# Logits from three products of split factors, with one logits tile and reductions in place of folds

## The edit

The logits' weights and the pooled tile are each split into a rounded f32r part and the rest (`wah`, `wal`, `ph`, `pl`), and the logits are three f32r products of these, accumulated. The weights are split once, ahead of the steps, by ScalarE and GpSimd; the pooled tile is split in each step, by a copy on ScalarE and a subtraction on VectorE. The logits tile `tl` and the pooled tiles have one buffer each, not two, with the waits set to match. The four folds of the maximum and the four of the sum become one `tensor_reduce` each. The probabilities' buffer `ag` that combine reads stays double.

```diff
-SM = 12
+SM = 6
...
-        wa = sb("wa", [P, 2, NA])
+        wah = sb("wah", [P, 2, NA], F32R)
+        wal = sb("wal", [P, 2, NA], F32R)
...
-        tl = sb("tl", [P, 2, NA])
-        half = sb("half", [P, 4, NF])
-        quart = sb("quart", [P, 2, NF])
+        tl = sb("tl", [P, NA])
         one = sb("one", [P, 3, NF])
         slab = sb("slab", [P, 2, 2, 2 * C])
...
-        pooled = sb("pooled", [P, 2, 2, P])
+        ph = sb("ph", [P, 2, P], F32R)
+        pl = sb("pl", [P, 2, P], F32R)
+        pooled = sb("pooled", [P, 2, P])
...
-        avgm = half[:].rearrange("p q f -> p (q f)")[:, 0:P]
+        avgm = one[:].rearrange("p q f -> p (q f)")[:, 0:P]
+        wat = y3[:].rearrange("p k a j r -> p (k a j r)")[:, 0:2 * NA].rearrange("p (a f) -> p a f", a=2)
...
-            sp.dma_start(wa[:], attn_wt.rearrange("(a p) f -> p a f", p=P)).then_inc(s_w, 16)
+            sp.dma_start(wat, attn_wt.rearrange("(a p) f -> p a f", p=P)).then_inc(s_w3, 16)
...
-                sp.dma_start(dst, tl[:, k]).then_inc(s_as, 16)
+                sp.dma_start(dst, tl[:]).then_inc(s_as, 16)
...
-            nc.gpsimd.memset(tlf[:, 0:2 * NS], 0.0).then_inc(s_zero, 1)
+            nc.gpsimd.memset(vtf[:, 0:2 * NS], 0.0).then_inc(s_zero, 1)
+            pool.wait_ge(s_wah, 1)
+            nc.gpsimd.tensor_tensor(wal[:], wat, wah[:].bitcast(F32), ALU.subtract).then_inc(s_wal, 1)
+            pool.wait_ge(s_wal, 1)
...
             def logits(t):
-                k = ring(t, 2)
-                wait(pe, s_pu, lin(t, 1, 1))
+                wait(pe, s_pl, lin(t, 1, 1))
                 wait(pe, s_sm, lin(t, SM, 1 - SM))
                 for n in range(2):
-                    for a in range(2):
-                        last = nc.tensor.matmul(psl[:, n, 0:NA // 2], pooled[:, k, a],
-                                                wa[:, a, n * (NA // 2):(n + 1) * (NA // 2)],
-                                                start=(a == 0), stop=(a == 1))
+                    terms = [(p_part, w_part, a) for a in range(2)
+                             for p_part, w_part in ((pl, wah), (ph, wal), (ph, wah))]
+                    for m, (p_part, w_part, a) in enumerate(terms):
+                        last = nc.tensor.matmul(psl[:, n, 0:NA // 2], p_part[:, a],
+                                                w_part[:, a, n * (NA // 2):(n + 1) * (NA // 2)],
+                                                start=(m == 0), stop=(m == len(terms) - 1))
                 last.then_inc(s_l, 1)
...
+            act.wait_ge(s_w3, 16)
+            nc.scalar.activation(wah[:], wat, ACT.Copy).then_inc(s_wah, 1)
...
             def exp(t):
                 k = ring(t, 2)
-                wait(act, s_sm, lin(t, SM, 6))
-                nc.scalar.activation(tl[:, k], tl[:, k], ACT.Exp, scale=SCALE).then_inc(s_exp, 1)
+                wait(act, s_sm, lin(t, SM, 3))
+                nc.scalar.activation(tl[:], tl[:], ACT.Exp, scale=SCALE).then_inc(s_exp, 1)
 
             def pool_out(t):
-                k, b = ring(t, 2), image(t)
+                b = image(t)
                 wait(act, s_um, lin(t, 1, 1))
-                wait(act, s_l, lin(t, 1, -1))
+                wait(act, s_l, lin(t, 1))
+                wait(act, s_pl, lin(t, 1))
                 for a in range(2):
-                    last = nc.scalar.activation(pooled[:, k, a], psx[:, a * P:(a + 1) * P], ACT.Identity,
+                    last = nc.scalar.activation(pooled[:, a], psx[:, a * P:(a + 1) * P], ACT.Identity,
                                                 scale=pscale[:, b, a:a + 1], bias=pbias[:, b, a:a + 1])
                 last.then_inc(s_pu, 1)
+                wait(act, s_pu, lin(t, 1, 1))
+                nc.scalar.activation(ph[:], pooled[:], ACT.Copy).then_inc(s_ph, 1)
 
...
+            def pooled_lo(t):
+                wait(dve, s_ph, lin(t, 1, 1))
+                nc.vector.tensor_tensor(pl[:], pooled[:], ph[:].bitcast(F32), ALU.subtract).then_inc(s_pl, 1)
+
             def softmax_in(t):
                 k = ring(t, 2)
-                lg = tl[:, k].rearrange("p (q f) -> p q f", q=Q)
+                lg = tl[:].rearrange("p (q f) -> p q f", q=Q)
                 wait(dve, s_l, lin(t, 1, 1))
-                wait(dve, s_as, lin(t, 16, -16))
-                nc.vector.tensor_tensor(tl[:, k].rearrange("p (a f) -> p a f", a=2), psl[:, :, 0:NA // 2],
+                wait(dve, s_as, lin(t, 16))
+                nc.vector.tensor_tensor(tl[:].rearrange("p (a f) -> p a f", a=2), psl[:, :, 0:NA // 2],
                                         ab[:].rearrange("p (a f) -> p a f", a=2), ALU.add).then_inc(s_sm, 1)
                 dve.wait_ge(s_sm, lin(t, SM, 1))
-                nc.vector.tensor_tensor(half[:], lg[:, 0:4], lg[:, 4:8], ALU.max).then_inc(s_sm, 1)
+                nc.vector.tensor_reduce(one[:, 0], lg.rearrange("p q f -> p f q"), AX.X, ALU.max).then_inc(s_sm, 1)
                 dve.wait_ge(s_sm, lin(t, SM, 2))
-                nc.vector.tensor_tensor(quart[:], half[:, 0:2], half[:, 2:4], ALU.max).then_inc(s_sm, 1)
-                dve.wait_ge(s_sm, lin(t, SM, 3))
-                nc.vector.tensor_tensor(one[:, 0], quart[:, 0], quart[:, 1], ALU.max).then_inc(s_sm, 1)
+                nc.vector.tensor_tensor(lg, lg, over_q(one[:, 0]), ALU.subtract).then_inc(s_sm, 1)
+
+            def softmax_out(t):
+                k = ring(t, 2)
+                e = tl[:].rearrange("p (q f) -> p q f", q=Q)
+                wait(dve, s_exp, lin(t, 1, 1))
+                nc.vector.tensor_reduce(one[:, 1], e.rearrange("p q f -> p f q"), AX.X, ALU.add).then_inc(s_sm, 1)
                 dve.wait_ge(s_sm, lin(t, SM, 4))
-                nc.vector.tensor_tensor(one[:, 1], one[:, 0], lg[:, 8], ALU.max).then_inc(s_sm, 1)
+                nc.vector.reciprocal(one[:, 2], one[:, 1]).then_inc(s_sm, 1)
                 dve.wait_ge(s_sm, lin(t, SM, 5))
-                nc.vector.tensor_tensor(lg, lg, over_q(one[:, 1]), ALU.subtract).then_inc(s_sm, 1)
-
-            def softmax_out(t):
-                k = ring(t, 2)
-                e = tl[:, k].rearrange("p (q f) -> p q f", q=Q)
-                wait(dve, s_exp, lin(t, 1, 1))
-                nc.vector.tensor_tensor(half[:], e[:, 0:4], e[:, 4:8], ALU.add).then_inc(s_sm, 1)
-                dve.wait_ge(s_sm, lin(t, SM, 7))
-                nc.vector.tensor_tensor(quart[:], half[:, 0:2], half[:, 2:4], ALU.add).then_inc(s_sm, 1)
-                dve.wait_ge(s_sm, lin(t, SM, 8))
-                nc.vector.tensor_tensor(one[:, 0], quart[:, 0], quart[:, 1], ALU.add).then_inc(s_sm, 1)
-                dve.wait_ge(s_sm, lin(t, SM, 9))
-                nc.vector.tensor_tensor(one[:, 1], one[:, 0], e[:, 8], ALU.add).then_inc(s_sm, 1)
-                dve.wait_ge(s_sm, lin(t, SM, 10))
-                nc.vector.reciprocal(one[:, 2], one[:, 1]).then_inc(s_sm, 1)
-                dve.wait_ge(s_sm, lin(t, SM, 11))
                 nc.vector.tensor_tensor(e, e, over_q(one[:, 2]), ALU.mult).then_inc(s_sm, 1)
 
...
                     softmax_out(t + 3)
+                if present(t + 4):
+                    pooled_lo(t + 4)
```

More of the change, by code:

```diff
@@ L9 @@
 ACT = mybir.ActivationFunctionType
+AX = mybir.AxisListType
 B, H, W, C = 2, 256, 256, 256
@@ L32 @@
 KJ_AT = (1, 2, 0)
-W_DMAS = 6
+W_DMAS = 5
 ZEROED = 7
@@ L152, in build @@
         NS = B * (C + 1)
-        tlf = tl[:].rearrange("p k f -> p (k f)")
-        mean_c, rstd_c = (tlf[:, n * NS:(n + 1) * NS].rearrange("p (b c) -> p b c", b=B) for n in range(2))
+        vtf = vtok[:, 2].rearrange("p q c -> p (q c)")
+        mean_c, rstd_c = (vtf[:, n * NS:(n + 1) * NS].rearrange("p (b c) -> p b c", b=B) for n in range(2))
         psv = ps("psv", [P, 2, 512])
@@ L168, in build @@
         s_wl = sem("s_conv_weights_lo")
+        s_w3 = sem("s_logit_weights")
+        s_wah = sem("s_logit_weights_hi")
+        s_wal = sem("s_logit_weights_lo")
         s_zero = sem("s_zeroed")
@@ L190, in build @@
         s_pu = sem("s_pooled_evacuated")
+        s_ph = sem("s_pooled_hi")
+        s_pl = sem("s_pooled_lo")
         s_l = sem("s_logits")
@@ L674, in softmax_in @@
                 dve.wait_ge(s_sm, lin(t, SM, 2))
-                nc.vector.tensor_tensor(quart[:], half[:, 0:2], half[:, 2:4], ALU.max).then_inc(s_sm, 1)
-                dve.wait_ge(s_sm, lin(t, SM, 3))
-                nc.vector.tensor_tensor(one[:, 0], quart[:, 0], quart[:, 1], ALU.max).then_inc(s_sm, 1)
-                dve.wait_ge(s_sm, lin(t, SM, 4))
-                nc.vector.tensor_tensor(one[:, 1], one[:, 0], lg[:, 8], ALU.max).then_inc(s_sm, 1)
-                dve.wait_ge(s_sm, lin(t, SM, 5))
@@ L695, in softmax_out @@
+                dve.wait_ge(s_sm, lin(t, SM, 4))
                 nc.vector.reciprocal(one[:, 2], one[:, 1]).then_inc(s_sm, 1)
-                dve.wait_ge(s_sm, lin(t, SM, 11))
+                dve.wait_ge(s_sm, lin(t, SM, 5))
                 nc.vector.tensor_tensor(e, e, over_q(one[:, 2]), ALU.mult).then_inc(s_sm, 1)
```

## The program it belongs to

```python
pooled = xb.reshape(B, C, h, s, w, s).mean(axis=(3, 5))        # 2x2 means, 128x128 places
a = pooled_tokens @ attn_w.T + attn_b                           # 256 -> 648 logits a place
a = softmax(a.reshape(B, h*w, heads, 9, 9).transpose(0,2,1,3,4) * scale, axis=-1)
v = einsum('blpi,poi->blpo', cols, Wp)                          # 9 products 256x256 a place
o = einsum('bnlpq,bnlqd->bnlpd', a, v)                          # 8 heads of 32
y = fold(o, (H, W), 3, 1, 2)                                    # overlapping windows summed
y = y @ proj_w.T + proj_b
return x + y
```

## The kernel as it stood

| | |
|---|---|
| time, median of 3 (lowest to highest) | 4827.65 us (4823.2 to 4829.28) |
| the profiled execution: time, span | 4829.09 us, 4827.5 us |
| granted TensorE clock, mean over the span | 0.997 of full speed |
| busy: PE, PEld, DVE, ACT, POOL | 89%, 74%, 87%, 34%, 50% |
| DMA engines, mean busy tenths of a slice, past the statistics | 8 |
| logits' matmuls, L452 | 2048 instructions, 602.8 us busy |
| folds to the maximum, mean ns (L673, L675, L677, L679) | 468, 313, 233, 241 |
| folds to the sum, mean ns (L687, L689, L691, L693) | 1206, 1643, 235, 233 |
| passes over 648 elements, mean ns (L670, L681, L697) | 821, 833, 833 |

### One profiled run, no edit

The page is one execution under the profiler, slowest core; times in us unless marked ns, Lnnn a source line. Parts: engine busy times, 40 slices in busy tenths (PEclk is TensorE's granted clock), DMA queues, the critical chain, the costliest instruction groups (busy, mean ns, idle before and its releaser), DMA issues.

```text
span 4827.5 us, 149590 instructions
## 1 busy us (share of the span) xinstructions
PE 4295.0 (89%) x56848; PEld 3586.0 (74%) x56848; DVE 4199.2 (87%) x6996; ACT 1629.6 (34%) x3334; POOL 2392.1 (50%) x1807
## 2 busy tenths in 40 slices
PE   0001999999999999999999999999999999999998
PEld 0001788888888888888888888888888888888886
DVE  7988788888888998888898888889888888888995
ACT  0000333333333333333333333333333333333332
POOL 0001455555555555555555555555555555555553
PEclk9999999999999999999999999999999999999999
DMA  9794888888888888888888888888888888888885
GB/s 362 304 356 180 231 245 240 241 241 240 243 241 234 243 240 240 241 244 238 242 240 242 237 240 243 237 240 242 240 242 236 241 240 241 240 246 235 242 241 170
DMA packets 1000848, 1180.41 MB, mean 245 GB/s; under 512 B 416580, under 2 KB 863944, under 8 KB 995784
## 3 DMA queue, kind: packets, MB, share of 16 engines
q1 hardware_dynamic: 715400, 607.59, 42.1%
q0 software_dynamic: 110656, 402.70, 25.4%
q10 hardware_dynamic: 174080, 160.50, 14.5%
HBM read 627.02 MB, written 220.18 MB: 175 GB/s over the span
## 4 chain that ended last, share of the span: by engine, by line
PE 77%; DVE 13%; DMA 5%; issue 4%; ACT 1%; DVEq 0%; SPq 0%; ACTq 0%; POOL 0%
PE psv L426 30%; PE psc L468 19%; PE psp L479 16%; PE psl L452 10%; DMA agvg<-in_x 4%; DVE xl L662 3%; DVE y L713 2%; DVE res L612 2%; PE psx L488 1%; DVE slab L612 1%; DVE tl L681 1%; DVE tl L670 1%; DVE res L721 1%; DVE slab L619 1%; ACT vtok L558 0%
## 5 line engine op out<-in xcount | busy, mean ns | idle before, releaser
L426 PE MATMUL psv<-wvh,xl 128*128 128x256 f32 (+1 forms) x3072 | 1158.5, 377 | 24.8 <-ACT vtok L558 23.3
L468 PE MATMUL psc<-agvg 126*32 126x78 f32 x40960 | 1115.0, 252 | 37.0 <-issue 20.1
L468 PEld LDWEIGHTS psc<-agvg 126*32 126x32 f32 x40960 | 987.8, 112 | 193.9 <-issue 117.1
L369 POOL TENSOR_TENSOR res<-res,pb 128x1024 f32<-128x1024 f32 (+1 forms) x256 | 637.9, 2492 | 879.8 <-DVE res L721 871.1
L426 PE MATMUL psv<-wvh,xh 128*128 128x256 f32 (+1 forms) x3072 | 1037.3, 338 | 0.0
L426 PE MATMUL psv<-wvl,xh 128*128 128x256 f32 (+1 forms) x3072 | 1037.0, 338 | 0.0
L479 PE MATMUL psp<-wp,y 128*128 128x256 f32 x4096 | 995.0, 386 | 4.2 <-DVE res L721 4.0
L662 DVE TENSOR_TENSOR xl<-xraw,xh 128x1024 fp32r<-128x1024 f32 x256 | 937.2, 3661 | 4.5 <-ACT xh L547 4.5
L479 PEld LDWEIGHTS psp<-wp,y 128*128 128x128 f32 x4096 | 737.1, 189 | 130.4 <-issue 48.9
L362 POOL DMA_DIRECT2D res<-in_x x254 | 183.5, 722 | 1027.9 <-DMA out_y<-res 1004.5
L426 PEld LDWEIGHTS psv<-wvh,xl 128*128 128x128 f32 x3072 | 579.7, 189 | 147.8 <-ACT vtok L558 67.2
(11 more groups left out here) (70 smaller groups left out, 4433.7 us busy)
## 6 DMA issues: line engine op xcount, KB each, us to landing
agvg<-in_x SPq DMA_DIRECT2D x32, 4096.0 KB, 12.7
slab<-in_x POOLq DMA_DIRECT2D x256, 512.0 KB, 6.7
xraw<-in_x SPq DMA_DIRECT2D x512, 256.0 KB, 5.5
res<-in_x POOLq DMA_DIRECT2D x254, 512.0 KB, 7.1
out_y<-res POOLq DMA_DIRECT2D x254, 512.0 KB
agvg<-vtok ACTq DMA_DIRECT2D x1024, 126.0 KB
agvg<-vtok SPq DMA_DIRECT2D x1024, 126.0 KB
scr_probs<-tl SPq DMA_DIRECT2D x256, 324.0 KB
```

The source lines that it names most:

```text
L369: nc.gpsimd.tensor_tensor(tile, tile, pb[:].unsqueeze(1).unsqueeze(1).broadcast_to([P, 2, n, C]), ALU.add).then_inc(s_rb, 1)
L426: last = nc.tensor.matmul(psv[:, bank, at * C:(at + n) * C], x_part[:, k, 2 * a + row, first:first + P], w_part[:, a, ki, kj].rearrange("p ...
L468: last = nc.tensor.matmul(psc[part, s % 2, n // 4, 3 * GR * (g - g0):3 * GR * (g - g0 + 1)], vg[0:KP, k, g, n * HD:(n + 1) * HD], probs[:, n],
```

## Timing with the edit

About level: a run takes 0.39% less time than it did.

The changed kernel takes 4809.51 us (median of 7 runs, 4798.56 to 4814.57) against 4828.02 us before: ratio 0.9961, 95% interval 0.9949 to 0.9973. That is 18.5 us faster, inside the forecast range, but a third of the forecast 56 us.

What follows compares the result with a forecast made beforehand. The prediction took TensorE to bound the kernel past the statistics: 4828 us less 49 us (logits) and 10 us (waits) gives 4769 us, put at 4772 us for small new waits, 8 times in 10 between 4738 and 4812 us.

Steps and rivals of the forecast that it cites:

- TensorE's saving: Logits: twelve f32r products at 1.75 us replace eight f32 instructions at 1.94 us, 0.19 us a step, about 49 us.
- the cost of going from f32 to f32r: The type switch moves from the convolution's head to the logits' head and should cancel, so nothing was charged.
- The step that failed: Past the statistics, a change counts by what it takes from TensorE's row or waits; VectorE is not the limit.
- few waits on TensorE: TensorE goes through a column pair in about 16.8 us and waits little, so it was taken as the bound.
- A shorter softmax lets the exponential come earlier: On ScalarE, the exponential and with it the convolution's second evacuation were to come earlier, with little back from waits.
- the 10 us that waits were to give back: Waits for the second evacuation (28.1 us in 2000 us) and evacuated sums (32.9 us): about 10 us back over the run.
- The rounding on ScalarE: The new rounding fits between the logits' end and the convolution's first evacuation, charged at nothing.
- the rival: Bias addition waits for the previous store on the single logits tile: 0.4 us a step, 102 us, 4880 us; slower 0.10.

## Review

### Why the prediction had the direction and missed the size

The cause of the measured 18.5 us is this: the split logits took 0.39 us a step off TensorE, some 100 us in all, and about half (0.18 us a step) came back at once as a longer wait for a bank of the convolution, which ScalarE frees only behind an exponential that hangs on VectorE. Another 0.13 us a step came back in small pieces elsewhere. With that exponential moved behind the evacuation the changed kernel took 4744.01 us, 65.5 us less; the kernel before gained only 19 us from the same move, so with that wait gone the change is worth 62.5 us. That 4809.51 us lies within the forecast range is luck: the saving on TensorE was twice the forecast one, and four fifths of it did not reach the end.

- **TensorE's saving was mis-sized, by half.** The forecast took 0.19 us a step and let the cost of going from f32 to f32r cancel. The products take 0.15 us, as scaled. But the convolution's first product had held the row 0.36 us instead of 0.12 us behind the f32 logits, and behind f32r logits it does not; the logits' own first product takes 0.23 us, 0.08 us more than the others. With the transposes (0.08 us shorter) the stretch from their head to the second convolution group fell from 3.82 to 3.43 us, 0.39 us a step.
- **The step that failed: that time off TensorE's row comes off the end, and that VectorE is no limit.** The forecast read few waits on TensorE (28.1 us in 2000 us for that evacuation) as a sign that its own row sets the time. But a second path to the same group was nearly as long. From the end of combine, one runs on TensorE through projection, transposes, logits, the two 256-column groups and the first two-column group; the other through VectorE's rest of x (x less its rounded part), residual, bias, maximum and subtraction, then the exponential and the evacuation. Shortening the first by 0.39 us left the second in charge: the distance of the first two two-column groups grew from 1.68 to 1.86 us a step, and with the exponential moved it was 1.60 us. The other 0.13 us lie scattered over the rest of the step and were not traced to one cause.
- **"A shorter softmax lets the exponential come earlier" did not hold, nor did the 10 us that waits were to give back.** The four folds to the maximum took 1.26 us, the one reduction takes 1.37 us. From the start of the bias addition to the end of the subtraction it is 3.07 us before and 3.09 us after. The exponential comes 0.08 us earlier in the step, as the rest of x takes 3.49 us and not 3.66 us, and the first two-column group's head comes 0.31 us earlier, so the exponential now starts 0.48 us behind that head, 0.23 us more than before. The waits for the evacuated tile grew over the whole run, from 67.2 to 114.4 us for weight loads and from 23.3 to 49.8 us for products.
- **The sum's reduction did count, in a way the forecast did not see.** With folds in place of both reductions the changed kernel took 4848.35 us, 38.8 us more. The sum's first fold then runs beside GpSimd's addition (2.00 us on average for 288 elements, where the maximum's takes 0.48 us), and VectorE comes late to the next window sums. Combine catches that up; the time is lost at the same bank of the convolution, where the two groups are 1.99 us apart. The rest of x is longer there (3.65 us, not 3.49 us) and makes the exponential later; how the folds bring that about stays open.
- **In this order of ScalarE neither half pays alone.** With reductions and single tiles but an f32 product the kernel took 4849.22 us, with the split and single tiles but folds 4848.35 us; both are slower than the 4825.72 us before, and only together they gain. Why the first of the two lies 23.5 us above before is not settled: its steps are longer in combine (4.49 us against 4.40 us) and the first projection, and no releaser there explains it.
- **Two things came as forecast.** The rounding on ScalarE, charged at nothing, fits: the first evacuation starts 0.21 us behind the second 256-column group's head, against 0.20 us before. And the rival did not come. The single logits tile was to make the bias addition wait for the store and add 102 us to 4779 us (that is 4881 us, not the 4880 us given). In the whole run VectorE waited 6.1 us for it.

The Trainium skill, "SBUF — State Buffer", section "Who interferes with whom", says that a VectorE instruction with two SBUF inputs contends with a GpSimd instruction that reads SBUF, and that a `tensor_reduce` never does. The traces agree: with the folds put back, the 288-element fold beside GpSimd's addition took 2.59 us, and in the changed kernel the reduction over all 648 elements took 1.41 us (3040.63 us) with that addition running from 3040.51 to 3042.90 us.

### What to carry to other kernels

Few waits on the busiest engine do not say that its work is the limit: before counting a saving there, take the chain through the other engines to the same bank or tile and see by how much it is shorter, since a saving beyond that difference can turn into a wait. Look in a helper engine's fixed order for an instruction with a late input that stands ahead of one that frees a bank; moving it made both kernels here faster, and in the changed one it was worth 65.5 us, more than three times what the change gave without it. When an instruction is replaced, price it beside what another engine runs at that time: a fold of 288 elements took 0.48 us for the maximum and 2.00 us for the sum, beside GpSimd's addition.

### What the runs showed of the hardware

- A reduction over 9 places that lie 288 bytes apart took 1.35 us (median) for 648 f32 elements, where a two-input pass over as many took 0.83 us. The Trainium skill, "VectorE: DVE Perf Modes", section "The perf-mode tier table", puts both at the same 1x rate for f32; here the reduction is slower by 1.6 times, and the measurement decides. Whether the stride is the cause was not tried.
- The first f32r product behind f32 work starts the next one late: 0.36 us instead of 0.12 us for 256 columns, 0.23 us instead of 0.15 us for 324 columns behind the transposes, and 0.42 us instead of 0.23 us for 512 columns behind the projection. Changing the logits' type moved that cost and made it smaller.
- The rest of x, one two-input pass over 1024 elements, took 1.22 us in a step of the changed kernel with the exponential moved, where GpSimd's mean subtraction began only near its end (from 3025.02 us, the subtraction from 3025.90 us), and 4.24 us in a step of the changed kernel where that subtraction and the slab sum ran beside it. In the changed kernel it is 3.49 us on average, the longest instruction on the path through VectorE.
